# Scores of a cross attention as one float32r product of stacked high and low parts

## The edit

Each head's keys and queries are split into a part rounded to float32r (high) and the rest (low). The 128 rows of the operands of one product hold, for a head of 32 rows, high and low keys in turn against high, high, low and low queries. So one float32r product gives all four partial products of the scores; the zero-padded queries go. Keys are split by GpSimd while the scan runs, and high (unsplit) and low keys stored to DRAM separately; queries are split by ScalarE and VectorE after their projection and stored to DRAM too. From there they are loaded in the stacked layout, and GpSimd copies them into float32r tiles, four tiles of keys (128x2888) and one of queries (128x1600) for each batch. A product has 362 columns, one more than is needed (the halves overlap). Tiles move in SBUF, and loads of weights for the stages after come later.

```diff
+        KHI = [at(19200 + 362 * j, SH, dt=F32R) for j in range(2)]
+        KLO = [beside(first, SH) for first in (36992, 37353, 37714, 40832)]
...
-                    first = i // 2 * S + i % 2 * SH
-                    sp.dma_start(kx_dram[b, :, first:first + SH], kv_stage(g)[:, 0:SH]).then_inc(s_kv[g % 6], 16)
+                    first, n = i % 2 * SH, key(g)
+                    sp.dma_start(kx_dram[b * KD + i // 2, :, first:first + SH], KRAW[n % 4]).then_inc(s_kst[n % 4], 16)
+                    sp.wait_ge(k_split, 2 * n + 2)
+                    sp.dma_start(kl_dram[b * KD + i // 2, :, first:first + SH], KLO[n % 4]).then_inc(s_kst[n % 4], 16)
...
+            def load_keys(b, m):
+                n = KD * b + m
+                if n >= 2:
+                    sp.wait_ge(converted, 5 * ((n - 2) // KD) + KEY_TURN[(n - 2) % KD])
+                for s in range(4):
+                    src = (kx_dram, kl_dram)[s % 2][n, :, :]
+                    sp.dma_start(KIN[n % 2][s * DH:(s + 1) * DH, :].rearrange("d (j s) -> d j s", j=4),
+                                 src.rearrange("(j d) s -> d j s", d=DH)).then_inc(s_kin[n % 2], 16)
+
+            def load_queries(b):
+                if b:
+                    sp.wait_ge(converted, 5 * b - 2)
+                for s in range(4):
+                    src = (q_dram, ql_dram)[s // 2]
+                    sp.dma_start(QIN[s * DH:(s + 1) * DH, :].rearrange("d (h q) -> d h q", q=L),
+                                 src[:, :, :, b * L:(b + 1) * L].rearrange("d j m q -> d (j m) q")).then_inc(s_qin, 16)
...
+            for m in range(2):
+                load_keys(0, m)
+            for h in range(2):
+                part = slice(h * HALF, (h + 1) * HALF)
+                sp.wait_ge(qx_read, (h + 1) * KD)
+                for j in range(4):
+                    sp.dma_start(q_dram[:, j, :, part], QX[j * DH:(j + 1) * DH, :, part]).then_inc(s_qst, 16)
+                sp.wait_ge(qx_low, lows_before + (h + 1) * KD)
+                for j in range(4):
+                    sp.dma_start(ql_dram[:, j, :, part], QXL[j * DH:(j + 1) * DH, :, part]).then_inc(s_qst, 16)
+                if h == 0:
+                    sp.wait_ge(s_qst, stored_before + 128)
+                    load_queries(0)
+                    for m in range(2, KD):
+                        load_keys(0, m)
+                    load_values(0, 0)
+            sp.wait_ge(s_qst, stored_before + 256)
...
             def scores(b, h, e):
 
                 pe.wait_ge(x_free, b * H1 + (h + 1))
+                m, j = h // 4, h % 4
+                if j == 0:
+                    pe.wait_ge(converted, b * 5 + max(3, KEY_TURN[m]))
                 for half in range(2):
-                    last = pe.matmul(PS[0:L, 2 * (h % 2) + half, 0:SH], QBX[e][:, h // 4, h % 4, :],
-                                     KX[e][:, h // 4, half * SH:(half + 1) * SH], start=True, stop=True)
+                    last = pe.matmul(PS[0:L, 2 * (h % 2) + half, 0:SH + 1], QZ[e][:, (j * KD + m) * L:(j * KD + m + 1) * L],
+                                     KZ[m][:, j * S + half * (SH - 1):j * S + half * (SH - 1) + SH + 1], start=True, stop=True)
                 last.then_inc(x_full, 1)
...
-                    act.activation(kv_stage(g)[:, 0:SH], PS[:, kv_bank(g), 0:SH], ACT.Identity,
-                                   bias=col("bk", i // 2)).then_inc(kv_ev, 1)
+                    n = key(g)
+                    if n >= 4:
+                        act.wait_ge(s_kst[n % 4], keys_stored(n, n % 4))
+                    act.activation(KRAW[n % 4], PS[:, kv_bank(g), 0:SH], ACT.Identity, bias=col("bk", i // 2)).then_inc(kv_ev, 1)
...
+            for n in range(2 * KD):
+                h, m = n // KD, n % KD
+                act.wait_ge(qx_read, n + 1)
+                if n >= 3:
+                    act.wait_ge(qx_low, lows_before + n - 2)
+                act.activation(QXH[n % 3], QX[:, m, h * HALF:(h + 1) * HALF], ACT.Copy).then_inc(qx_high, 1)
...
+            for n in range(B * 2 * KD):
+                g = n // (2 * KD) * NKV + n % (2 * KD)
+                pool.wait_ge(kv_ev, g + 1)
+                if n >= 2:
+                    pool.wait_ge(k_split, 2 * n - 2)
+                pool.tensor_copy(KHI[n % 2], KRAW[n % 4]).then_inc(k_split, 1)
+                pool.wait_ge(k_split, 2 * n + 1)
+                if n >= 4:
+                    pool.wait_ge(s_kst[n % 4], keys_stored(n, n % 4))
+                pool.tensor_tensor(KLO[n % 4], KRAW[n % 4], KHI[n % 2], ALU.subtract).then_inc(k_split, 1)
...
-            pool.memset(QBX[0], 0.0).then_inc(pad_ready, 1)
-            pool.wait_ge(qx_read, 2 * KD)
-            pool.memset(QBX[1], 0.0).then_inc(pad_ready, 1)
-            pool.wait_ge(pad_ready, 6)
+
+            def convert_queries(b, e):
+
+                pool.wait_ge(s_qin, b * 64 + (64 + qin_before))
+                pool.tensor_copy(QZ[e], QIN).then_inc(converted, 1)
+
+            def convert_keys(b, m):
+
+                pool.wait_ge(s_kin[m % 2], b * 128 + (m // 2 * 64 + 64 + kin_before[m % 2]))
+                pool.tensor_copy(KZ[m], KIN[m % 2]).then_inc(converted, 1)
 
             def xattn_pool(b, prev, nxt, e):
-                if b is not None:
-                    if not isinstance(b, int) or b:
-                        pool.wait_ge(x_free, b * H1 - (H1 - 2))
-                    for s in range(4):
-                        rows = slice(s * DH, (s + 1) * DH)
-                        pool.tensor_copy(QBX[e][rows, :, s, :], QX[rows, :, bass.ds(b * L, L)]).then_inc(qbx, 1)
-
-            xbatches(pool, xattn_pool)
+                for m in range(KD):
+                    pool.wait_ge(x_full, b * H1 + 4 * (m + 1))
+                    convert_keys(nxt, m)
+                    if m == 1:
+                        convert_queries(nxt, 1 - e)
+
+            for m in range(2):
+                convert_keys(0, m)
+            convert_queries(0, 0)
+            for m in range(2, KD):
+                convert_keys(0, m)
+            for b in range(B - 1):
+                xattn_pool(b, None, b + 1, b % 2)
...
+                    part, n = slice(h * HALF, (h + 1) * HALF), h * KD + m
+                    v.wait_ge(qx_high, highs_before + n + 1)
+                    v.tensor_tensor(QXL[:, m, part], QX[:, m, part], QXH[n % 3], ALU.subtract).then_inc(qx_low, 1)
```

More of the change, by code:

```diff
@@ L159, in program @@
         BCS = at(19648, T, rows=2 * N)
-        ALOG, AA, KEEP, INV, TINY = (at(20448 + 64 * j, KD, N) for j in range(5))
+        ALOG, AA, KEEP, INV, TINY = (at(36672 + 64 * j, KD, N) for j in range(5))
         sm = at(20800, 8, rows=N)
@@ L176, in program @@
         xkw, xvw = at(33600, KC, D), at(33600 + KC * D, KC, D)
-        STG = [SQ[:, :, :].rearrange("p k t -> p (k t)")[:, D * j:D * (j + 1)] for j in range(6)]
+        VSTG, KRAW = ([SQ[:, :, :].rearrange("p k t -> p (k t)")[:, first + n * j:first + n * (j + 1)] for j in range(places)]
+                      for first, n, places in ((0, D, 3), (3 * D, SH, 4)))
+        KHI = [at(19200 + 362 * j, SH, dt=F32R) for j in range(2)]
+        KLO = [beside(first, SH) for first in (36992, 37353, 37714, 40832)]
         LATE_STG = [at(6400 + D * j, D) for j in range(6)]
-        kx_dram = nc.dram_tensor("keys", [B, P, KD * S], F32).ap()
+        kx_dram, kl_dram = (nc.dram_tensor(name, [B * KD, P, S], F32).ap() for name in ("keys", "keys_low"))
+        q_dram, ql_dram = (nc.dram_tensor(name, [DH, 4, KD, T], F32).ap() for name in ("queries", "queries_low"))
         vx_dram = nc.dram_tensor("values", [B, P, SJ * D], F32).ap()
-        s_x, s_consts, s_wa, s_dw = sem("x_loaded"), sem("consts_loaded"), sem("gate_weights_loaded"), sem("delta_w_loaded")
+        s_x, s_consts, s_wa, s_dw = sem("x_loaded_then_keys_stored"), sem("consts_loaded"), sem("gate_weights_loaded"), sem("delta_w_loaded_then_queries_stored")
         s_rows_out, s_bc = sem("bc_rows_stored"), [sem(f"bc_loaded_{e}") for e in range(4)]
-        s_kv, kv_full, kv_ev = [sem(f"kv_stored_{j}") for j in range(6)], sem("kv_bank_full"), sem("kv_bank_read")
-        gate_pe, gate_act, setup = sem("gate_product"), sem("gate_act"), sem("setup_dve")
+        s_vst, s_kst = [sem(f"values_stored_{j}") for j in range(3)], [sem(f"keys_stored_then_loaded_{j}") for j in range(3)] + [s_x]
+        keys_before = [0, 0, 0, 16]
+        k_split, kv_full, kv_ev = sem("keys_split"), sem("kv_bank_full"), sem("kv_bank_read")
+        gate_pe, gate_act, setup = sem("gate_product"), sem("gate_act"), sem("setup_dve_then_queries_low")
         dve = Count(sem("dve_done"))
         proj, proj_ev = sem("projected"), sem("projection_read")
-        sp_dve, sp_act = sem("softplus_dve"), sem("softplus_act")
+        sp_dve, sp_act = sem("softplus_dve"), sem("softplus_act_then_queries_high")
         ad_ready, ad_free = sem("decay_ready"), sem("decay_read")
@@ L219, in kv_bank, with key, value, value_stage @@
             return (4 + g) % 8 if g < 8 else 4 + g % 4
```

(125 more changed lines are left out.)

3 lines of the change are left out of this document (removed).

## What the kernel has to compute

```python
def _L1_xattn_ref(x, y, Wq, bq, Wk, bk, Wv, bv, W1, b1, W2, b2):
    ...
    q = (x @ Wq + bq).reshape(B, N, NUM_HEADS, HEAD_DIM)
    k = (y @ Wk + bk).reshape(B, M, NUM_HEADS, HEAD_DIM)
    v = (y @ Wv + bv).reshape(B, M, NUM_HEADS, HEAD_DIM)
    scale = 1.0 / np.sqrt(HEAD_DIM)
    scores = jnp.einsum('bnhd,bmhd->bhnm', q, k) * scale
    attn = jax.nn.softmax(scores, axis=-1)
    out = jnp.einsum('bhnm,bmhd->bnhd', attn, v).reshape(B, N, IMAGE_DIM)
    h = jax.nn.relu(out @ W1 + b1)
    return h @ W2 + b2
```

## The kernel as it stood

| what | value |
|---|---|
| profiled execution, time and span | 2309.97 us, 2308.4 us |
| TensorE, VectorE, ScalarE, GpSimd busy | 2060.7, 1493.0, 864.5, 105.1 us |
| granted TensorE clock, mean | 0.953 of full speed |
| first score product of the second cross attention in the chain of work | 1570.80 us |
| one turn of the chain there (two pairs of heads, from 1582.10 to 1592.23 us) | 10.13 us |
| share of the chain in the f32 score products (L963) | 7% |

### One profiled run, no edit

One profiled execution on the slowest core, in us unless ns is written; L12 is line 12 of the kernel. 1 busy time (PEld: TensorE's weight loads), 2 busy tenths in 40 slices (PEclk: granted clock), 3 DMA queues, 4 the chain that ended last, 5 costly groups with the idle time before them and its releaser, 6 DMA issues.

```text
span 2308.4 us, 27121 instructions
## 1 busy us (share of the span) xinstructions
PE 2060.7 (89%) x9777; PEld 1351.1 (59%) x9777; DVE 1493.0 (65%) x2013; ACT 864.5 (37%) x1362; POOL 105.1 (5%) x166
## 2 busy tenths in 40 slices
PE   5999999999998798999999988987888888969997
PEld 3555555556565697777777745845555555534443
DVE  2899998776767448999997335534555551056664
ACT  2533333211120237888886213313444442021221
POOL 0000000110101030000001100001000000000000
PEclk9999999999999799999999997589999999979998
DMA  5556653623223138999996200040211200300000
GB/s 188 190 169 174 189 171 102 241 89 122 85 93 128 40 108 313 362 360 361 361 360 255 91 0 1 0 175 1 103 52 51 96 7 1 150 0 5 10 5 11
DMA packets 89051, 301.39 MB, mean 131 GB/s; under 512 B 11352, under 2 KB 30540, under 8 KB 70412
## 3 DMA queue, kind: packets, MB, share of 16 engines
q1 hardware_dynamic: 80620, 276.48, 33.4%
q0 software_dynamic: 8352, 23.87, 3.2%
HBM read 252.50 MB, written 47.81 MB: 130 GB/s over the span
## 4 chain that ended last, share of the span: by engine, by line
PE 69%; DVE 13%; issue 10%; ACT 5%; POOL 1%; DMA 1%; SPq 0%; ACTq 0%; DVEq 0%
PE PS L963 7%; PE PS L1063 6%; PE PS L836 6%; PE PS L745 5%; PE PS L756 4%; PE PS L859 3%; PE PS L1080 3%; DVE ARENA L1584 3%; PE PS L840 3%; DVE ARENA L1568 2%; PE PS L975 2%; PE PS L1035 2%; PE PS L890 2%; PE PS L1042 2%; PE PS L935 2%
## 5 line engine op out<-in xcount | busy, mean ns | idle before, releaser
L1754 DVE TENSOR_TENSOR SPLIT<-REST,SPLIT 128x1024 fp32r<-128x1024 f32 x244 | 295.1, 1224 | 32.3 <-ACT SPLIT L1214 20.2
L1214 ACT ACTIVATE SPLIT<-REST 128x1024 fp32r<-128x1024 f32 x244 | 256.1, 1059 | 60.5 <-PE PS L863 37.4
L1947 DVE TENSOR_REDUCE ARENA<-PS 100x1 f32<-100x722 f32 x128 | 116.4, 909 | 166.0 <-PE PS L963 165.5
L963 PE MATMUL PS<-ARENA 128*100 128x361 f32 x512 | 191.1, 498 | 5.0 <-issue 4.7
L1342 ACT ACTIVATE SQ<-PS,ARENA 100x722 f32<-100x722 f32 x128 | 110.4, 863 | 211.7 <-DVE ARENA L1947 211.7
L836 PE MATMUL PS<-SPLIT 128*128 128x512 f32 x640 | 172.9, 392 | 1.5 <-issue 1.5
L1063 PE MATMUL PS<-ARENA 128*128 128x512 f32 (+1 forms) x336 | 137.0, 569 | 0.7 <-ACT ARENA L1400 0.7
L836 PEld LDWEIGHTS PS<-SPLIT 128*128 128x128 f32 x640 | 121.2, 190 | 27.0 <-issue 1.8
L745 PE MATMUL PS<-ARENA 128*100 128x361 f32 x384 | 124.3, 475 | 4.9 <-ACT ARENA L1175 4.9
L679 PE MATMUL PS<-ARENA 128*128 128x512 f32 (+1 forms) x288 | 128.5, 592 | 0.0
L674 PE MATMUL PS<-ARENA 128*128 128x361 f32 x384 | 123.2, 466 | 0.0
(11 more groups left out here) (290 smaller groups left out, 3536.6 us busy)
## 6 DMA issues: line engine op xcount, KB each, us to landing
REST<-in_wcr SPq DMA_DIRECT2D x120, 1024.0 KB, 5.5
ARENA<-bc_rows SPq DMA_DIRECT2D x32, 800.0 KB, 5.7
ARENA<-in_ctxT SPq DMA_DIRECT2D x16, 1083.0 KB, 9.9
keys<-SQ SPq DMA_DIRECT2D x64, 180.5 KB, 6.0
ARENA<-keys SPq DMA_DIRECT2D x8, 1444.0 KB
ARENA<-values SPq DMA_DIRECT2D x8, 1280.0 KB
values<-SQ SPq DMA_DIRECT2D x35, 256.0 KB, 6.2
ARENA<-in_wf POOLq DMA_DIRECT2D x33, 256.0 KB, 3.3
```

What stands on the lines that cost most here:

```text
L963: last = pe.matmul(PS[0:L, 2 * (h % 2) + half, 0:SH], QBX[e][:, h // 4, h % 4, :], KX[e][:, h // 4, half * SH:(half + 1) * SH], start=True ...
L1214: act.activation(CHW[c % 4].rearrange("p j o -> p (j o)"), CR[slot][:, c % 2 * CW:(c % 2 + 1) * CW], ACT.Copy).then_inc(ck_high, 1)
L1754: v.tensor_tensor(CLW[c % 4].rearrange("p j o -> p (j o)"), CR[slot][:, c % 2 * CW:(c % 2 + 1) * CW], CHW[c % 4].rearrange("p j o -> p (j ...
```

## On the chip

Run time went up by 2.8%.

The changed kernel takes 2377.45 us (median of four runs, 2374.71 to 2381.21) against 2313.28 us: a ratio of 1.0282, 95% interval 1.0262 to 1.0301, so some 64 us slower. The profiled execution took 2375.68 us (span 2374.1 against 2308.4).

| in the trace, us | before | after | behind by |
|---|---|---|---|
| first of 64 scan instructions | 80.5 | 86.7 | 6.2 |
| last of them | 377.9 | 439.6 | 61.7 |
| last f32r product of the experts (L836, now L909) | 1246.2 | 1305.6 | 59.4 |
| first product of the queries' projection (L953, L1026) | 1541.5 | 1607.1 | 65.6 |
| first score of the second cross attention | 1570.8 | 1638.7 | 67.9 |

The account below looks back on a forecast made before the run. It took the attention to be bound by a chain through engines other than TensorE, and the scan by VectorE: 2314 - 56 + 56 and 3 for the start, 2317 us. Range 2258 to 2350 us, chances 0.44 faster, 0.45 slower.

Parts of the forecast that it names:

- GpSimd's work in the scan holds up VectorE: Scan: 64 copies and 64 subtractions on GpSimd stop VectorE 0.46 us or more each; some 60 keys cost 56 us.
- loading stacked operands through memory and GpSimd's conversions run a batch ahead: Second cross attention: loads and conversions run a batch ahead; only the first batch may start a few us later.
- The chain through the other engines: Second cross attention: this chain sets the turn instead of TensorE, about 8.4 us, 1.75 less; 32 turns give 56 us.
- The clock: Attention: a lower granted clock, as TensorE idles more, would add to the slow side; no size given.
- the score products, forecast at 0.19 us each: Second cross attention: two float32r products of 362 columns per head, about 2 x 0.19 us, replace four f32 records.
- the forecast gain: Second cross attention: 56 us from 32 shorter turns, not the 140 us of work that TensorE loses.
- The start: Second cross attention: the first batch may start a few us later, put at 3 us in the sum.

## Review

### Why the prediction was wrong

The kernel became 64 us slower because the scan grew by 62 us and the second cross attention, which was to pay for that with 56 us, gave back 3: its key loads set the pace in place of the score products (without those of the later batches it took 326.1 us instead of 356.2), and TensorE's granted clock fell.

- **The cost was foreseen: GpSimd's work in the scan holds up VectorE.** The prediction put 56 us on it. The scan ended 62 us later: 6 us because it began later, and its rounds took 352.9 us instead of 297.4, 45 us of it because VectorE's instructions became longer (the scan instruction 1949 instead of 1824 ns on average). With the 128 GpSimd instructions turned into fills, which only write, the kernel took 2326.84 us instead of 2377.45, the scan began at its old time and VectorE's scan instruction took its old 1825 ns. The Trainium skill's page "SBUF — State Buffer", section "Who interferes with whom", states that a VectorE instruction with two SBUF inputs contends with GpSimd instructions that read SBUF and not with those that only write it; the trace agrees, with those 1949 and 1825 ns. The page also says that the loser fully blocks. No run here shows which instruction blocked which; in sum the loss is shared: a copy and a subtraction take 482 and 826 ns at their shortest, 1.31 us together, VectorE lost 0.71 us for each pair, and GpSimd's medians rose to 1242 and 1574 ns.
- **That 56 and 62 lie so near is partly luck.** The prediction let VectorE stand still for every GpSimd instruction, at 0.46 us each. With the measured 1.31 us a pair that rule gives 84 us for 64 pairs; 45 us were lost. The later start of the scan and the waits of the next point, which the prediction did not have, make up the rest.
- **A term left out of it:** ScalarE now waits for stores of the keys and values before it can use a staging place again (60.3 and 46.6 us for the values' and low keys' stores with the fills, against 1.9 and 3.0 us for the values' and keys' before), and VectorE for ScalarE. By these waits that is the 9 us that stayed in the rounds with the fills; no run took them away alone.
- **The step that failed: "loading stacked operands through memory and GpSimd's conversions run a batch ahead".** They were started ahead, but a batch of them takes as long as the batch that they should hide behind. A key tile of 1444 KB goes in four loads, each into 32 partitions, landing in 9.7 and 11.2 us at the median (high and low keys); the loads and conversions of a batch took 43.5 us, and the attention stayed at 356.2 us where 303 (359 less 56) had been forecast. I had counted the bytes as hidden and not looked at how fast the DMA engines take them: 189 GB/s at a busy share of 0.88. With as many bytes and rows over 128 partitions (and with the rows in another order in DRAM) they land in 4.9 and 5.8 us, the attention took 329.5 us and the kernel 2347.43. The same page of the Trainium skill, section "Door 1: The DMA port swizzle", states that partitions 0 to 31 reach 8 of 16 ports, with 189 GB/s measured there for a transfer of 1 MiB. The trace agrees in that the narrow loads are the slow ones; that it shows 189 GB/s too is chance, for its figure is the mean of the whole stage, with the loads of values and queries in it and the key loads going to four different groups of 32 partitions (207 GB/s in the 50 us in which the loads over 128 partitions moved 294).
- **The chain through the other engines was right, at the clock that it was worked out for.** 8.4 us instead of 10.13 were forecast for a turn (two pairs of heads). Without the key loads of the later batches, a turn takes 8.1 us where the clock stays full.
- **The clock was named, but stood outside the sum.** With fewer score products and with waits, TensorE's granted clock fell from 0.96 to 0.74 of full speed in the attention, a mixture of its levels of 2.4 and 1.2 GHz. At the lower one the value products of a turn take 2.23 instead of 1.25 us, and a turn that begins at it 9.3 to 10.1 us; the score products, forecast at 0.19 us each, took 0.36 on average over both levels (92.6 us for 256). Without key loads the attention took 326.1 us at a clock of 0.77; with 512 needless transposes added it took 309.2 us at 0.92. So some 17 us of the forecast gain were lost to the clock.
- **The start was put too low.** The prediction gave it 3 us. The first score came 2 us later against the stage before it, but the start went on inside the attention: in the run with the added transposes TensorE still waited 7.9 us for the first values and 5.8 us for the second batch's queries, and its first batch was no shorter than before (44.4 us).
- **Another 6 us of the slowdown lie before, between the experts and the queries' projection**, where the change touches no product (301.5 us against 295.3). They stayed when the costs of the scan and of the loads were both taken away (301.3 us). Single products of the value projection of layer 1's first attention took up to 1173 ns there, and 674 at most before. In the run without key loads, which is the same kernel up to there, none took over 673 ns, and the stretch took 298.4 us: so about 3 of the 6 us come and go between runs of the same code, with those long products among them, and the cause of the other 3 is open. That the long products are the clock's doing was not tried.
- **In sum:** the forecast was -56 for the attention, +56 for the scan, +3 for the start. Measured were -3, +62, +2, and some 6 us elsewhere. The cost came about as expected and the gain didn't. With the fills and the loads over 128 partitions together 2297.04 us were measured, 80 us less than the change and 17 less than before it; that kernel leaves out the low keys and takes other rows of keys, so it shows that the two causes account for the slowdown, and not that a correct kernel reaches this time.

### What to carry to other kernels

When a product is made cheaper by feeding it operands that are rearranged through DRAM, count the loads like an engine: bytes per turn over the rate that such transfers have shown. For narrow destinations the rate is not that of wide ones: here loads of 361 KB landed in 9.7 and 11.2 us into 32 partitions, and in 4.9 and 5.8 us over 128. An idle engine is not free either: GpSimd's copies and subtractions that read SBUF beside a VectorE that was busy without a gap cost VectorE 0.71 us a pair here, so price them before placing them there; whether they would cost less in another stage was not tried. And when TensorE's work is cut until it waits for others, look at its granted clock: here it fell from 0.96 to 0.74, and the terms that stayed on TensorE should have been taken at the lower clock too.

### What the runs showed of the hardware

Adding work to TensorE made the kernel shorter: 512 more transposes, in time in which it mostly waited, raised the granted clock from 0.77 to 0.92 and took 17 us off the stage (326.1 to 309.2; the ratio to the kernel before went from 1.0124 to 1.0067). Fills by GpSimd beside VectorE's two-input instructions cost these nothing (1825 against 1824 ns), while copies and subtractions stretched both engines. Loads of 361 KB land in about half the time when each spreads its rows over 128 partitions instead of 32.
